# Pair products of a recommender kernel: a third of the pairs with the batch on the partitions, summed on VectorE

### Which function is being tuned?

```python
e = stack([tbl_f[ids[:, f]] for f in range(40)], axis=1)        # 2048 x 40 x 64
p, q = e[:, rowidx], e[:, colidx]                               # 780 pairs i < j
z = einsum('bie,fie,bif->bi', p, param, q)                      # param: 64 x 780 x 64
h = concatenate([z, dense_ctx], axis=1)                         # 2048 x 796
h = maximum(h @ W_top1 + b_top1, 0.0)                           # 512
h = maximum(h @ W_top2 + b_top2, 0.0)                           # 256
y = h @ W_top3                                                  # 1
```

### What does the change do?

Field pairs 0 to 3 (8 fields) are "near". The 64 steps (k, m) of a chunk with m < 4 <= k are replaced by 64 "far" steps (k, t), one for each k >= 4 and each of the four batch tiles t of 128 rows. In a far step the embeddings of k are the stationary operand and the matrices with the 8 near fields the moving one, so that the result has the batch on the partitions and 2 x 8 pairs x 64 features on the free axis. VectorE multiplies it by the gathered rows of the near fields as they are (`near_rows`), and then sums over the 64 features with `tensor_reduce`, into `zb`. At the end of a chunk TensorE transposes `zb` (8 transposes) and ScalarE copies it into two blocks of `z`. In chunk 0 the far steps stand with their k; in chunks 1 to 3 they are spread evenly over steps 6 to 183. The remaining 131 steps keep the matmul sums. An own step is now four 64x64 matmuls on the four quadrants of the array straight from `q`, so ScalarE copies only one side, in four 64x512 copies. There are 6 instead of 10 buffers for gathered rows (the near rows have their own), and 8 instead of 12 field pairs have a second buffer in `q`. The layers of a chunk stand at steps 8, 12 and 16 of the next instead of 6, 10 and 14.

```diff
+NEAR = 4
+NF = 2 * NEAR
 for _k in range(KP):
-    STEPS += [(_k, m) for m in range(_k)]
+    STEPS += [(_k, m) for m in range(0 if _k < NEAR else NEAR, _k)]
...
+FAR = [(k, t) for k in range(NEAR, KP) for t in range(ROWT)]
+NR, NB = len(STEPS), len(FAR)
+NS = NR + NB
...
+    far_at = {6 + b * 180 // NB: b for b in range(NB)}
...
+            def far_products(c, n, b):
+                count = c * NB + b
+                k, t = FAR[b]
+                if count >= B_SLOTS:
+                    dve.wait_ge(far_added, count - B_SLOTS + 1)
+                dve.wait_ge(t_ready, c * NS + n + 1)
+                by = near_rows[:, c % 2, t:t + 1, :].to_broadcast([P, 2, B])
+                nc.vector.tensor_tensor(far_product[:, count % B_SLOTS, :, :],
+                                        t_ps[:, SLOT_OF[c, n] % T_SLOTS, :, :], by, ALU.mult)\
+                  .then_inc(product_ready, 1)
+
+            def add_far(c, b):
+                dve.wait_ge(product_ready, c * NS + FAR_AT[c][b] + 1)
+                if c > 0:
+                    dve.wait_ge(far_turned, c)
+                products, sums = pairs_of_far(far_product[:, (c * NB + b) % B_SLOTS, :, :], zb, b)
+                nc.vector.tensor_reduce(sums, products, AX.X, ALU.add).then_inc(far_added, 1)
+
             for c in range(CHUNKS):
...
+                for n, (kind, i) in enumerate(ORDER[c]):
+                    if kind == "near":
+                        near_product(c, n, i)
+                    else:
+                        far_products(c, n, i)
+                    if n > 0 and ORDER[c][n - 1][0] == "far":
+                        add_far(c, ORDER[c][n - 1][1])
...
                 if m is None:
-                    nc.tensor.matmul(out[:, 0, :], ws[:, 0:P], own_p[:, 0, :], start=True, stop=True)
-                    last = nc.tensor.matmul(out[:, 1, :], ws[:, P:2 * P], own_p[:, 1, :], start=True, stop=True)
...
+                    nc.tensor.matmul(out[0:64, 0, :], ws[0:64, 0:64], q[0:64, at[0], :], start=True, stop=True)
+                    nc.tensor.matmul(out[64:128, 0, :], ws[0:64, 64:128], q[0:64, at[1], :], start=True, stop=True)
+                    nc.tensor.matmul(out[0:64, 1, :], ws[64:128, 0:64], q[64:128, at[2], :], start=True, stop=True)
+                    last = nc.tensor.matmul(out[64:128, 1, :], ws[64:128, 64:128], q[64:128, at[3], :],
+                                            start=True, stop=True)
...
+            def multiply_far(c, n, b):
...
+                wait_slot(SLOT_OF[c, n])
+                out = t_ps[:, SLOT_OF[c, n] % T_SLOTS, :, :]
+                x = q[:, q_place(c, k), t * P:(t + 1) * P]
+                ws = wf[:, use % F_SLOTS, :]
+                nc.tensor.matmul(out[:, 0, :], x[0:64], ws[0:64], start=True, stop=True)
+                nc.tensor.matmul(out[:, 1, :], x[64:128], ws[64:128], start=True, stop=True).then_inc(t_ready, 1)
...
+            def turn_far(c):
+                pe.wait_ge(far_added, (c + 1) * NB)
+                wait_slot(TURN_SLOT[c])
+                for x in range(NZF):
+                    for t in range(ROWT):
+                        last = nc.tensor.transpose(t_ps[:, TURN_SLOT[c] % T_SLOTS, x, t * P:(t + 1) * P],
+                                                   zb[:, t, x * P:(x + 1) * P], ident[:, :])
+                last.then_inc(far_turned, 1)
```

More of the change, by code:

```diff
@@ L12, with _orders @@
 KP = FIELDS // 2
+NEAR = 4
+NF = 2 * NEAR
 STEPS = []
 for _k in range(KP):
-    STEPS += [(_k, m) for m in range(_k)]
+    STEPS += [(_k, m) for m in range(0 if _k < NEAR else NEAR, _k)]
     if _k % 4 == 3:
         STEPS.append((_k, None))
-NS = len(STEPS)
-FIRST = [STEPS.index((k, 0)) if k else 0 for k in range(KP)]
-OWN = [STEPS.index((4 * d + 3, None)) for d in range(KP // 4)]
+FAR = [(k, t) for k in range(NEAR, KP) for t in range(ROWT)]
+NR, NB = len(STEPS), len(FAR)
+NS = NR + NB
+def _orders():
+    first = []
+    for k in range(KP):
+        near = [r for r in range(NR) if STEPS[r][0] == k]
+        far = [b for b in range(NB) if FAR[b][0] == k]
+        items = [((j + 0.5) / len(near), ("near", r)) for j, r in enumerate(near)]
+        items += [((j + 0.4) / len(far), ("far", b)) for j, b in enumerate(far)]
+        first += [item for _, item in sorted(items)]
+    spread, near = [], 0
+    far_at = {6 + b * 180 // NB: b for b in range(NB)}
+    for n in range(NS):
+        if n in far_at:
+            spread.append(("far", far_at[n]))
+        else:
+            spread.append(("near", near))
+            near += 1
+    return [first] + [spread] * (CHUNKS - 1)
+ORDER = _orders()
+NEAR_AT = [{r: n for n, (kind, r) in enumerate(order) if kind == "near"} for order in ORDER]
+FAR_AT = [{b: n for n, (kind, b) in enumerate(order) if kind == "far"} for order in ORDER]
 GROUP, LAG = 4, 2
 ZT = 64
-NZ = -(-2 * NS // ZT)
-LAST_Z = 2 * NS // ZT * ZT
+NZ = -(-2 * NR // ZT)
+LAST_Z = 2 * NR // ZT * ZT
+NZF = NB // ROWT * 2 * NF // P
+NZALL = NZ + NZF
 GRAN = 1024
[L31 to L37, removed]
+PER_GRAN = GRAN // P
+NW = -(-NR // PER_GRAN)
+G_SLOTS, W_SLOTS, F_SLOTS, T_SLOTS, R_SLOTS, B_SLOTS = 6, 4, 3, 3, 8, 3
+TWICE = 8
 PIECES = H1 // P + H2 // P + 1
@@ L49, in z_place, with pair_of, due @@
     return block, v % groups, v // groups
-def pair_of(n, h, half):
-    k, m = STEPS[n]
+def pair_of(r, h, half):
+    k, m = STEPS[r]
     if m is None:
-        a = k - 3 + 2 * h + (1 - half)
+        a = k - 3 + 2 * h + half
         return 2 * a, 2 * a + 1
     return 2 * m + h, 2 * k + half
+def due(c, r):
+    return NEAR_AT[c][r] + 1 + LAG
+GROUPS = [(first, min(first + GROUP, NR)) for first in range(0, NR, GROUP)]
 def q_place(c, k):
@@ L67, in transposes_before @@
     if c == 0:
+        first = [k * (k - 1) // 2 + k // 4 for k in range(KP)]
         if n == 0:
@@ L70, in transposes_before @@
         for k in range(1, 9):
-            if n == FIRST[k] + max(0, k - 2):
+            if n == first[k] + max(0, k - 2):
                 out.append((0, k + 1))
@@ L74, in transposes_before @@
     else:
-        out += [(c, k) for k in range(TWICE, KP) if n == 6 + 8 * (k - TWICE)]
+        out += [(c, k) for k in range(TWICE, KP) if n == (4 + 5 * (k - TWICE) if k < 13 else 32 + 8 * (k - 13))]
     if c + 1 < CHUNKS:
-        out += [(c + 1, k) for k in range(TWICE) if n == (118 + 3 * k // 2 * 4 if c == 0 else 102 + 8 * k)]
+        out += [(c + 1, k) for k in range(TWICE) if n == (126 + 8 * k if c == 0 else 100 + 10 * k)]
     return out
-SLOT_OF, PIECE_SLOT, FREED = {}, {}, []
+SLOT_OF, TURN_SLOT, PIECE_SLOT, FREED = {}, {}, {}, []
+TURN_AT, LAYER_AT = 4, (8, 12, 16)
 def _slots():
@@ L93, in _slots @@
         for n in range(NS if c < CHUNKS else 1):
-            if c > 0 and (n == 6 or c == CHUNKS):
+            if c > 0 and (n == TURN_AT or c == CHUNKS):
+                take(c - 1, TURN_SLOT, ("far", c))
+            if c > 0 and (n == LAYER_AT[0] or c == CHUNKS):
                 take((c - 1, 0), PIECE_SLOT, ("layer", (c - 1) * PIECES + 2))
                 take((c - 1, 2), PIECE_SLOT, ("layer", (c - 1) * PIECES + 4))
-            if c > 0 and (n == 10 or c == CHUNKS):
+            if c > 0 and (n == LAYER_AT[1] or c == CHUNKS):
                 take((c - 1, 4), PIECE_SLOT, ("layer", (c - 1) * PIECES + 6))
-            if c > 0 and (n == 14 or c == CHUNKS):
+            if c > 0 and (n == LAYER_AT[2] or c == CHUNKS):
                 take((c - 1, 6), PIECE_SLOT, ("layer", (c - 1) * PIECES + 7))
@@ L152, in build @@
         w_in = [sem(f"w_in{s}") for s in range(W_SLOTS)]
+        wf_in = [sem(f"wf_in{s}") for s in range(F_SLOTS)]
+        near_rows_in = [sem(f"near_rows_in{k}") for k in range(NEAR)]
         rows_in = [sem(f"rows_in{s}") for s in range(G_SLOTS)]
@@ L159, in build @@
         summed = sem("summed")
+        far_added = sem("far_added")
+        far_turned = sem("far_turned")
+        far_ready = sem("far_ready")
         z_ready = sem("z_ready")
@@ L167, in piece_bank, with rows_slot, pairs_of_far @@
             return t_ps[:, PIECE_SLOT[c, piece // 2 * 2] % T_SLOTS, piece % 2, :]
+        def rows_slot(c, k):
+            return c * (KP - NEAR) + k - NEAR
+        def pairs_of_far(products, added, b):
+            k, t = FAR[b]
+            first = (k - NEAR) * 2 * NF
+            return products.rearrange("p h (j e) -> p (h j) e", e=E), added[:, t, first:first + 2 * NF]
         @block.sync
@@ L172, in _, with load_weights, load_far_weights @@
             sp.dma_start(ids_sb[:, 0:ROWT, :], by_row[:, 0:ROWT, :]).then_inc(ids_in, 16)
[L174 to L179, removed]
+            def load_weights(use):
+                g = use % NW
                 sp.dma_start(w[:, use % W_SLOTS, :], w_steps[:, g * GRAN:(g + 1) * GRAN])\
                   .then_inc(w_in[use % W_SLOTS], 16)
-            for g in range(W_SLOTS):
-                load_weights(0, g)
+            def load_far_weights(use):
+                k = use % (KP - NEAR)
```

(205 more changed lines are left out.)

39 lines of the change are left out of this document (26 added, 13 removed).

### What does the profiler show before the change?

The page is one execution under the profiler, slowest core; times in us unless marked ns, Lnnn a source line. Parts: engine busy times, 40 slices in busy tenths (PEclk is TensorE's granted clock), DMA queues, the critical chain, the costliest instruction groups (busy, mean ns, idle before and its releaser), DMA issues.

```text
span 1331.8 us, 16649 instructions
## 1 busy us (share of the span) xinstructions
PE 1284.0 (96%) x6864; PEld 456.6 (34%) x6864; DVE 902.3 (68%) x783; ACT 166.2 (12%) x217; POOL 604.7 (45%) x646
## 2 busy tenths in 40 slices
PE   0699999999999999999999999999999999999999
PEld 0233333333333333333343333333334333333333
DVE  0377777777527788778715878877761777888870
ACT  0111102001111101000121110100121110100101
POOL 7777777777777771666622660466500000000000
PEclk9899999999999999999999999999999999999999
DMA  5122222222212221222201221222210111111100
GB/s 170 42 60 74 75 74 74 74 60 75 59 43 74 75 74 55 70 71 72 66 14 42 79 63 49 61 70 71 70 32 16 49 48 48 48 48 48 33 0 1
DMA packets 37795, 77.34 MB, mean 58 GB/s; under 512 B 14404, under 2 KB 14404, under 8 KB 37576
## 3 DMA queue, kind: packets, MB, share of 16 engines
q1 hardware_dynamic: 17232, 55.26, 13.0%
q0 software_dynamic: 20480, 21.01, 6.9%
q10 hardware_dynamic: 8, 0.01, 0.0%
HBM read 76.22 MB, written 0.01 MB: 57 GB/s over the span
## 4 chain that ended last, share of the span: by engine, by line
PE 93%; POOL 4%; issue 1%; DMA 0%; ACT 0%
PE t_ps L351 50%; PE z_ps L365 27%; PE t_ps L378 6%; POOL rows L211 4%; PE x_ps L331 3%; PE t_ps L390 2%; PE t_ps L345 1%; PE t_ps L346 1%; PE t_ps L381 1%; PE t_ps L352 1%; PE t_ps L398 1%; DMA rows<-tbl,ids_sb 0%; DMA ids_sb<-ids 0%; ACT z_last L249 0%; ACT y_sb L265 0%
## 5 line engine op out<-in xcount | busy, mean ns | idle before, releaser
L314 DVE TENSOR_TENSOR product<-t_ps,q 128x1024 f32<-128x1024 f32 x760 | 878.9, 1216 | 297.8 <-PE t_ps L352 297.8
L211 POOL DMA_INDIRECT rows<-tbl,ids_sb x640 | 604.1, 944 | 355.9 <-issue 185.6
L352 PE MATMUL t_ps<-q,w 64*128 64x512 f32 x1520 | 713.6, 608 | 0.0
L351 PE MATMUL t_ps<-q,w 64*128 64x512 f32 x1520 | 713.0, 607 | 0.0
L351 PEld LDWEIGHTS t_ps<-q,w 64*128 64x128 f32 x1520 | 262.7, 187 | 395.1 <-DVE product L314 199.9
L365 PE MATMUL z_ps<-product,ones 128*32 128x512 f32 x3120 | 378.3, 599 | 0.0
L352 PEld LDWEIGHTS t_ps<-q,w 64*128 64x128 f32 x1520 | 262.7, 187 | 0.0
L365 PEld LDWEIGHTS z_ps<-product,ones 128*32 128x32 f32 x3120 | 82.0, 109 | 267.7 <-DVE product L314 143.4
L231 ACT COPY q<-x_ps 128x512 f32<-128x512 f32 x80 | 46.8, 585 | 662.1 <-PE x_ps L331 662.1
L331 PE MATMUL x_ps<-ident,rows 128*128 128x128 f32 x320 | 54.6, 295 | 44.8 <-DMA rows<-tbl,ids_sb 44.8
L314 DVE TENSOR_TENSOR product<-t_ps,own_q 128x1024 f32<-128x1024 f32 x20 | 24.5, 1224 | 93.7 <-PE t_ps L346 93.3
(11 more groups left out here) (21 smaller groups left out, 89.6 us busy)
## 6 DMA issues: line engine op xcount, KB each, us to landing
w<-w_steps SPq DMA_DIRECT2D x100, 512.0 KB, 3.4
rows<-tbl,ids_sb POOLq DMA_INDIRECT x640, 2.4
w_sb<-w SPq DMA_DIRECT2D x1, 1792.0 KB, 10.7
w_sb<-w SPq DMA_DIRECT2D x1, 512.0 KB, 11.3
ids_sb<-ids SPq DMA_DIRECT2D x1, 240.0 KB, 8.9
z_last<-dense_t SPq DMA_DIRECT2D x1, 128.0 KB, 8.7
ids_sb<-ids SPq DMA_DIRECT2D x1, 80.0 KB, 2.1
y<-y_sb ACTq DMA_DIRECT2D x4, 2.0 KB
```

Source lines behind the costliest of these rows:

```text
L211: nc.gpsimd.indirect_dma_start(rows[:, s, t, h * E:(h + 1) * E], None, tables[2 * k + h], bass.IndirectOffsetOnAxis(idx, axis=0)).then_inc ...
L314: nc.vector.tensor_tensor(product[:, i % R_SLOTS, :, :], t_ps[:, SLOT_OF[c, n] % T_SLOTS, :, :], by, ALU.mult)\
L351: nc.tensor.matmul(out[:, 0, :], ws[0:64, 0:P], x[0:64], start=True, stop=True)
L352: last = nc.tensor.matmul(out[:, 1, :], ws[64:128, 0:P], x[64:128], start=True, stop=True)
```

### How fast was the old version?

| | before |
|---|---|
| time, median of 3 runs | 1333.73 us (1333.72 to 1333.73) |
| the profiled execution's own time | 1333.64 us |
| its span in the trace | 1331.8 us |
| TensorE busy | 1284.0 us (96%) |
| TensorE weight loads (overlapping) | 456.6 us (34%) |
| VectorE busy | 902.3 us (68%) |
| GpSimd busy | 604.7 us (45%) |
| ScalarE busy | 166.2 us (12%) |
| chain that ended last: TensorE / GpSimd | 93% / 4% |
| granted TensorE clock, mean | 0.997 |

### Did it help?

| | before | after |
|---|---|---|
| time, median | 1333.72 us | 1393.26 us (4 runs, 1392.49 to 1394.24) |
| span of the profiled execution | 1331.8 us | 1391.7 us |
| TensorE busy | 1284.0 us | 1237.5 us |
| VectorE busy | 902.3 us | 1176.4 us |

What follows compares the result with a forecast made beforehand. The prediction took VectorE to become the limit: 1174 us of its own work plus 47, 78 and 41 us of idle stretches gave 1340 us, and 24 us of scattered waits made 1364 us, range 1335 to 1395 us.

Steps and rivals of the forecast that it cites:

- The size of the loss: Whole kernel: 1364 us predicted, 8 chances in 10 for 1335 to 1395 us; slower had chance 0.82.
- VectorE becomes the limit: Whole kernel: 780 products of 1.135 us and 256 reductions of 1.13 us give VectorE 1174 us, making it the limit.
- The price of a reduction, taken from a product of the same size: Far steps: no row showed a 128x1024 reduction, so 1.13 us each was estimated from the product, 289 us together.
- the strongest way to a faster kernel: Far steps: reduction at half price, VectorE loses 145 us, TensorE sets the pace, near 1225 us; chance of faster 0.12.
- TensorE's 124 us lie off the path: 256 steps lose column sums of 0.485 us on TensorE, about 124 us, which was said not to shorten the time.
- The idle stretches around it: Start, chunk ends and end, where VectorE has nothing to do: 47, 78 and 41 us added to its work.
- 47 us at the start: First 50 us of the kernel: VectorE idle for 47 us because the gathers are not in yet.
- 78 us for the three chunk ends: Three chunk ends: VectorE idle for 26 us at each while the layers run, 78 us in all.
- 41 us at the end: End of the kernel: 41 us in the sum, where the row read shows 39 us idle in the last 42.
- 24 us of scattered waits: All chunks: TensorE's bursts of sums and transposes starve VectorE through only three result buffers, 6 us a chunk.
- "26 us" each: Each chunk end: first layer idled VectorE for 26.2 us; with the small second layer and queued work, 26 us kept.
- the 50 us window: Start of the kernel: the first 50 us, from which VectorE's 47 us of idle time was read.

### Why was the prediction right, and where it was short?

**The main cause.** The kernel became 59.5 us slower (1333.7 to 1393.3) because the summing over features moved from TensorE to VectorE, and VectorE had less room for it than it cost. The 256 reductions take 1.13 us each from start to start, 289 us, and VectorE, busy for 902.3 us before, is busy for 1176.4, 274.1 more. Of the 429.5 us of the span before in which it was idle (1331.8 - 902.3), 215 stayed idle, mostly at the start, at the layers and at the end; the 214 us that were left could not take the 274. With the reductions cut to a sixteenth of their size the kernel took 1253.7 us, 139.5 less than the changed kernel and 80 less than the kernel before.

**The size of the loss: short by half.** The prediction expected 1364 us, 30 us more than before; it became 59.5 us more, and 1393.3 us lies under 2 us inside the upper end of the stated range, 1395. The mechanism held; what was too small is one term of the sum, told below.

**VectorE becomes the limit: right.** The prediction added 780 products of 1.135 us and 256 reductions of 1.13 us to 1174 us of VectorE work; the trace has 1176.4. In the middle stretches of chunks 1 to 3 VectorE is busy for 267.5 to 268.2 us of 270. A second reduction of a quarter of the size, 83.0 us of VectorE's time in all, made the kernel 75.1 us slower.

**The price of a reduction, taken from a product of the same size: right.** 1210 ns for 1024 elements beside 1216 for a product. What the prediction named as the strongest way to a faster kernel, a reduction at half the price because it reads SBUF, did not come about. The 1225 us that it put on that case were too few as well, and no sum stood beside them: with only a sixteenth of each reduction left the kernel still took 1253.7 us. The Trainium skill, "VectorE: DVE Perf Modes", section "The perf-mode tier table", lists `tensor_reduce` with a 1x micro-op only, for SBUF as for PSUM; the trace agrees, with 1210 ns for a reduction from SBUF and 1216 for a product from PSUM.

**TensorE's 124 us lie off the path: right in the main.** The prediction gave the 124 us of column sums that TensorE no longer does no part in the time. With as many matmuls put back on TensorE (136.4 us, multiplying by zeros), the kernel took 33.2 us more, a quarter of it. What the prediction did not say is that the saving isn't there in full without the reductions either: with these cut to a sixteenth, the kernel is 80 us faster than before, and not by the 142 us that the sums and the own pairs amount to (124 and 18.4 us). VectorE then still has 931.6 us of work and 5% of the chain of waits, and TensorE's busy time is 92.5 us below that before.

**The idle stretches around it: the step that was short.** The prediction allowed 47 us at the start, 78 us for the three chunk ends, 41 us at the end (its row gives 39; the other 2 are not explained) and 24 us of scattered waits, 190 us. The trace has 54.4, 103.4, 38.5 and about 19, some 215 us. By luck the end and the scattered waits came out 7.5 us below their terms, which makes up for the 7.4 us that the start took more. Nearly all of the missing 25 us is one term, the chunk ends: 78 us rested on "26 us" each, the idle time of the first layer, with the second layer thought to be hidden behind what is still queued. The three buffers hold less than that: ahead of the first layer at the second chunk end VectorE had 3.5 us of work left (from 700.55 to 704.03 us). The first layer still idles VectorE for 22.84 us and the second for 7.08 us, and with 5.9 us of smaller waits around them, nearly all in the stretch of 17 steps there that holds no reduction, it is 35.8 us at the second and third chunk end. The second layer could have been read from the trace of the kernel before: soon after the wait for the first layer, which ends at 380.76 us, VectorE waits again, for 8.15 us, and so it does at each of the three chunk ends. The first of them:

```profile
393.52 4.62 DVE L314 TENSOR_TENSOR product<-t_ps,q 128x1024 f32<-128x1024 f32 x4 [8.15 <-PE t_ps L352]
```

The start, too, lasted longer than the 50 us window that its term was read from, in both kernels: TensorE waits for gathered rows until 54.5 us in the changed one, and VectorE is busy for 7.58 us of the first 62, for 7.57 in the kernel before. The predicted 1364 us, plus these 25 us, 2 us more VectorE work and 2 us by which the time exceeds the span, is the measured 1393.

**The own pairs: a gain, hidden here.** Put alone into the kernel before, the four 64x64 matmuls took it from 1334.2 to 1320.1 us. They cannot explain a slower kernel; how much of their gain is left in the changed kernel was not measured.

### What carries over to other kernels?

Before moving work from the engine that sets the pace to one with slack, add up what the second engine will have to do, plus the stretches in which it cannot work at all (start, layers in between, end); here 1176 us of work and 215 us of such stretches came to more than the old time, though the engine was busy for only 68% before. Slack that lies in blocks where the other engine does something else is no room for new work: the idle 26 us of the first layer stayed idle for the most part, because three buffers hold only a few microseconds of work (22.84 us were left of it). A window read for such a stretch has to reach past its end: the second layer's wait stood in the trace before and was missed. And a change with two parts deserves two timings: the smaller part alone is 14 us faster.

### What did the runs show of the hardware?

VectorE's float32 reduction over the innermost axis followed the elements read: a step of 1024 elements a partition advanced VectorE by 1.13 us, one of 256 by 0.33 us and one of 64 by 0.125 us, so about 1.05 ns an element and 0.06 us beside it ((1.13 - 0.125) / 960, and 0.125 - 64 x 0.00105). Sixteen sums out of 1024 elements cost no more than a plain product that writes all 1024 (1210 and 1216 ns recorded). Back to back these instructions start 1.13 us apart although each is recorded with 1.21 to 1.22 us, so that a sum of mean durations (256 x 1210 ns = 309.7 us) overstates their cost by about 7%.
